# Head 0's rows sent inside SBUF, earlier first row maxima, expert layers ending in the loop's first steps, and experts chosen by VectorE and GpSimd together

**Profile.** One profiled execution on the slowest core, in us unless ns is written; L12 is line 12 of the kernel. 1 busy time (PEld: TensorE's weight loads), 2 busy tenths in 40 slices (PEclk: granted clock), 3 DMA queues, 4 the chain that ended last, 5 costly groups with the idle time before them and its releaser, 6 DMA issues.

```text
span 196.8 us, 4893 instructions; the slowest of 8 cores (196.3 to 196.8 us)
## 1 busy us (share of the span) xinstructions
PE 177.8 (90%) x1756; PEld 70.0 (36%) x1756; DVE 171.8 (87%) x223; ACT 158.5 (81%) x324; POOL 100.3 (51%) x238
## 2 busy tenths in 40 slices
PE   6998989998999999899999899998999998999960
PEld 6945733365323223232233223222322332322350
DVE  3698798999999999999999999999999999929150
ACT  3356443437999999999999999999999999999940
POOL 2780491987737385256518453953565184541020
PEclk9999999999999999999999999999999999999996
DMA  5911267130022111203120000000000000000001
GB/s 139 263 67 30 61 182 219 46 112 3 22 63 57 29 42 55 74 13 88 27 64 5 13 5 2 7 14 3 5 14 7 0 5 13 2 14 6 3 14 39
DMA packets 10222, 9.00 MB, mean 46 GB/s; under 512 B 3318, under 2 KB 9206, under 8 KB 10198
## 3 DMA queue, kind: packets, MB, share of 16 engines
q1 hardware_dynamic: 8006, 8.41, 14.8%
q0 software_dynamic: 2048, 0.15, 0.8%
q10 hardware_dynamic: 144, 0.13, 0.2%
HBM read 5.72 MB, written 2.23 MB: 40 GB/s over the span
## 4 chain that ended last, share of the span: by engine, by line
DVE 65%; PE 17%; issue 5%; ACT 5%; DMA 4%; SPq 1%; POOL 1%; ACTq 0%
DVE pmax L606 60%; ACT probs L748 4%; PE psO L944 4%; DMA x<-in_x 4%; PE psE L891 3%; PE psM L866 3%; PE psE L791 2%; PE psO L898 2%; PE psE L924 1%; DVE parts L551 1%; PE psE L806 1%; DVE xn L543 1%; DVE stats L534 1%; PE psM L924 1%; PE psO L891 1%
## 5 line engine op out<-in xcount | busy, mean ns | idle before, releaser
L606 DVE TENSOR_REDUCE pmax<-psM 128x1 f32<-128x1024 f32 x128 | 145.6, 1212 | 2.8 <-PE psM L866 2.5
L748 ACT ACTIVATE probs<-psE 128x512 f32<-128x512 f32 x244 | 128.0, 602 | 5.7 <-PE psE L924 4.2
L944 PE MATMUL psO<-probs,v_aug 128*26 128x256 f32 x1024 | 80.8, 388 | 2.0 <-ACT x L739 0.4
L924 PE MATMUL psE<-qM,kM 26*128 26x512 f16 x244 | 58.0, 383 | 0.5 <-ACT probs L748 0.5
L483 POOL DMA_DIRECT2D qM<-m_rows x64 | 35.8, 564 | 40.0 <-ACT m_rows L718 40.0
L866 PE MATMUL psM<-kM,qM 24*128 24x512 f16 x256 | 48.9, 384 | 7.0 <-DVE pmax L606 3.7
L866 PEld LDWEIGHTS psM<-kM,qM 24*128 24x128 f16 x256 | 12.1, 91 | 60.4 <-DVE pmax L606 50.0
L944 PEld LDWEIGHTS psO<-probs,v_aug 128*26 128x26 f32 x1024 | 19.4, 103 | 32.1 <-issue 25.1
L447 POOL TENSOR_SCALAR rowmax<-pmax 128x1 f32<-128x1 f32 x64 | 17.9, 286 | 16.4 <-DVE pmax L606 15.4
L924 PEld LDWEIGHTS psE<-qM,kM 26*128 26x128 f16 x244 | 17.1, 91 | 9.5 <-ACT probs L748 6.7
L473 POOL TENSOR_TENSOR amT<-x 26x256 f32<-26x256 f32 x12 | 8.6, 720 | 0.9
(11 more groups left out here) (135 smaller groups left out, 139.0 us busy)
## 6 DMA issues: line engine op xcount, KB each, us to landing
kM<-k_slots SPq DMA_DIRECT2D x32, 48.0 KB
qM<-q_slots SPq DMA_DIRECT2D x32, 48.0 KB
x<-in_x SPq DMA_DIRECT2D x4, 256.0 KB, 5.2
qM<-m_rows POOLq DMA_DIRECT2D x64, 2.0 KB, 1.7
k_slots<-parts SPq DMA_DIRECT2D x4, 224.0 KB, 2.9
w_ffn<-in_w_ffn SPq DMA_DIRECT2D x1, 834.0 KB, 9.0
k_slots<-parts SPq DMA_DIRECT2D x4, 112.0 KB, 3.0
w_end<-in_w_end SPq DMA_DIRECT2D x1, 258.0 KB, 3.0
```

The lines of the kernel that those rows point to most:

```text
L606: dve.tensor_reduce(pmax[:, h % 2, qt, c:c + 1], psM[:, m % 2, :, :], AX.XY, ALU.max).then_inc(m_done, 1)
L748: act.activation(probs[:, n % NPB, :], ring(n), ACT.Exp, scale=SCALE).then_inc(exp_done, 1)
L924: pe.matmul(ring(n), kM[rows, h, j * P:(j + 1) * P], qM[rows, h, :], start=True, stop=True).then_inc(scores_ready, 1)
L944: mm = pe.matmul(tiled(psO[32 * g:32 * g + VROWS, 0:HQ]), v_aug[:, key_tile(s, half), h // 2, w0:w0 + VROWS], share(probs[:, (2 * u + half ...
```

**Starting point.**

| What | Value |
|---|---|
| Time, median of 3 runs | 199.02 us (199.0 to 199.21) |
| The profiled execution: time, and span of its slowest core | 198.64 us, 196.8 us |
| Spans of the 8 cores | 196.3 to 196.8 us |
| TensorE, matmul | 177.8 us, 90% of the span |
| VectorE (DVE) | 171.8 us, 87% |
| ScalarE (ACT) | 158.5 us, 81% |
| GpSimd (POOL) | 100.3 us, 51% |
| Row maxima on VectorE (L606), 128 units | 145.6 us; 60% of the chain that ended last |
| Exponentials on ScalarE (L748), 256 in all | 134.9 us (128.0 and 6.9) |
| Keys' slots stored, from issue to landing | 2.9 and 3.0 us (median) |
| Rows of maxima sent within SBUF by GpSimd's queue, issue to landing | 1.7 us (median) |

**Computes.**

```python
def _layernorm(x, axis=-1, eps=1e-05):
    m = jnp.mean(x, axis=axis, keepdims=True)
    v = jnp.var(x, axis=axis, keepdims=True)
    return (x - m) / jnp.sqrt(v + eps)

# attention: x is (2, 2048, 128), h = 16, dh = 8
q = _split_heads(query @ q_w.T + q_b, h) / scale
k = _split_heads(query @ k_w.T + k_b, h)
v = _split_heads(query @ v_w.T + v_b, h)
scores = jnp.einsum('bhqd,bhkd->bhqk', q, k)
attn = jax.nn.softmax(scores.astype(jnp.float32), axis=-1).astype(query.dtype)
ctx = jnp.einsum('bhqk,bhkd->bhqd', attn, v)
out = ctx @ out_w.T + out_b

# experts: F = 512, E = 8, R = 16, TOP_K = 2
logits = jnp.einsum('bsd,ed->bse', hidden_states, gate_w) + gate_b
scores = jax.nn.softmax(logits, axis=-1)
top_v, top_i = jax.lax.top_k(scores, TOP_K)
val_sum = top_v.sum(axis=-1)
for e in range(E):
    gate = (top_i == e).sum(axis=-1) * val_sum
    inter = hidden_states @ wi.T + bi + (hidden_states @ lora_A[e].T) @ lora_B[e].T
    out = out + gate[..., None] * (relu(inter) @ wo.T + bo)

xn = _layernorm(x, axis=-1)
x = x + attention(xn) + experts(xn)
```

**Change tried.** Head 0's rows of `kM` and `qM` are copied from `parts` in SBUF by transfers of the SyncE and GpSimd queues, and do not go through DRAM; the stores and loads for the other heads follow. The low parts are one VectorE operation on `psM` and the high part, without the matmul by minus the identity. Three of four groups of V, the last projection and the choice of experts now stand among the first five units of maxima, and GpSimd does part of the choice's small operations. The last pieces of both expert layers go into the loop's steps 0 to 7, where before only two pieces were; products with V start in step 9 and catch up with two in every third step, for which `probs` has 26 buffers in place of 12. The diff, cut to its core:

```diff
-WARM, WARM_BEFORE, WARM_AGAIN = 18, 10, 3
-Y_STEP = 1
+WARM, WARM_BEFORE, WARM_AGAIN, WARM_ROWS = 18, 10, 3, 4
+LOOP_PIECES = {0: ("base", 3), 1: ("low_rank", 6), 2: ("low_rank", 7), 4: ("second", 0), 5: ("second", 1),
+               6: ("second", 2), 7: ("second", 3)}
+Y_STEP, FIRST_PRODUCTS, CATCH = 7, 9, 3
 TAIL = NSTEP - STEPS - LEAD + 2
...
-NPB = 12
+NPB = 26
...
+def product_steps():
+    at, u = {}, 0
+    for t in range(FIRST_PRODUCTS, NSTEP):
+        at[u], u = t, u + 1
+        if (t - FIRST_PRODUCTS) % CATCH == CATCH // 2 and t - u >= PV_LAG and u % (2 * STEPS) not in (0, 2 * STEPS - 1):
+            at[u], u = t, u + 1
+    return at
...
-        psKQ = [psM[:, g // 2, g % 2, :] for g in range(NG)] + [psO[:]]
+        psKQ = [psM[:, 0, 0, :], psM[:, 0, 1, :], psM[:, 1, 0, :], psO[:], psM[:, 1, 1, :]]
...
@@ -261,9 +298,10 @@
         odd_bank = [t[:, a:a + D] for t, a in ((psE[:, 2, :], 0), (psM[:, 1, 0, :], 0), (psO, 0), (psE[:, 2, :], 2 * D))]
-        EXPERTS = [("base", 1), ("fill", "am0"), ("fill", "am1"), ("low_rank", 0), ("low_rank", 1), ("base", 2),
-                   ("low_rank", 2), ("low_rank", 3), ("base", 3), ("low_rank", 4), ("low_rank", 5), ("low_rank", 6),
-                   ("low_rank", 7), ("second", 0), ("second", 1)]
+        PIECES = {1: (("fill", "v1"),), 2: (("fill", "v2"),), 3: (("fill", "v3"),), 4: (("base", 0), ("fill", "am0")),
+                  5: (("low_rank", 0),), 6: (("base", 1),), 7: (("low_rank", 1),), 8: (("fill", "am1"),), 9: (("low_rank", 2),),
+                  10: (("low_rank", 3),), 11: (("visit", 0),), 12: (("base", 2),), 13: (("low_rank", 4),), 15: (("low_rank", 5),)}
         bank_of, bank_after = ring_order()
...
+        def direct_k(queue, g, part, done=None):
+            at = ROWS * g
+            if part == 0:
+                queue.dma_start(kM[at:at + PAIR_ROWS, 0, :],
+                                parts[0:DH, g, 0:1, :].broadcast_to([DH, 2, G])).then_inc(done or k_direct[g // 2], 16)
+            else:
+                queue.dma_start(kM[at + PAIR_ROWS:at + DOTS, 0, :], parts[0:DH, g, 1, :]).then_inc(done or k_direct[g // 2], 16)
...
-            for n, g in enumerate(G_ORDER[:3]):
-                sp.wait_ge(lo_ready, n + 1)
-                store(g, 0)
-            place_k(0, 0)
-            place_q(0, 0)
-            place_k(1, 0)
-            for n, g in enumerate(G_ORDER[3:]):
-                sp.wait_ge(lo_ready, 3 + n + 1)
-                store(g, 0)
-            place_q(1, 0)
-            place_k(2, 0)
-            place_k(3, 0)
...
+            sp.wait_ge(hi_ready, 1)
+            direct_k(sp, 0, 0)
+            sp.wait_ge(hi_ready, 2)
+            direct_q(sp, 0, 0)
+            direct_q(sp, 1, 0)
+            sp.wait_ge(lo_ready, 2)
+            direct_q(sp, 0, 1)
+            sp.wait_ge(lo_ready, 3)
+            direct_k(sp, 1, 1)
+            sp.wait_ge(hi_ready, 4)
+            direct_k(sp, 2, 0)
+            store(0, 0)
+            store(NG, 0)
+            sp.wait_ge(lo_ready, 4)
+            direct_k(sp, 2, 1)
...
+            load_pair(0)
...
             load_pair(1)
+            for g in G_ORDER:
+                store(g, 1)
             load_w("w_end")
...
+            def inverse_deviation(g):
+                js = slice(g * GT, (g + 1) * GT)
+                pool.wait_ge(var_ready, g + 1)
+                if g >= 2:
+                    pool.tensor_tensor(var_eps[:, js], mv[:, js, 1], eps[:], ALU.add).then_inc(eps_added, 1)
+                    pool.wait_ge(eps_added, g - 1)
+                pool.tensor_tensor(rstd[:, js], var_eps[:, js], minus_half[:], ALU.pow).then_inc(rstd_ready, 1)
+            inverse_deviation(0)
+            pool.wait_ge(var_ready, 2)
+            pool.wait_ge(norms_read, 1)
+            pool.tensor_tensor(roots[:], bases[:], powers[:], ALU.pow).then_inc(rstd_ready, 1)
+            pool.wait_ge(rstd_ready, 2)
+            of_norm = of_norms(roots)
+            for i in range(2):
+                pool.tensor_scalar(factor[:, i:i + 1], of_norm[:, i, 0:1], of_norm[:, 1 - i, 1:2],
+                                   of_norm[:, i, 2:3], ALU.mult, ALU.min).then_inc(factors_ready, 1)
             inverse_deviation(2)
-            pool.tensor_copy(ident_h[:], ident[:]).then_inc(consts, 1)
             inverse_deviation(3)
-            for s in range(2):
-                pool.wait_ge(masks_ready, s + 1)
...
+            pool.wait_ge(lo_ready, 1)
+            direct_k(pool, 0, 1, k_pool)
+            pool.wait_ge(hi_ready, 3)
+            direct_k(pool, 1, 0, k_pool)
+            pool.wait_ge(lo_ready, 2)
+            direct_q(pool, 1, 1, q_pool)
+            bc = lambda a: a.unsqueeze(2).broadcast_to([P, GT, E])
+            ranks = rank_w[:].unsqueeze(1).broadcast_to([P, GT, E])
+            pool.wait_ge(bank_read, visit_no["ga1"] + 1)
+            pool.wait_ge(loaded["w_rows"], 16)
+            pool.tensor_tensor(gate[:], ga[:, :, 0:E], gate_row.unsqueeze(1).broadcast_to([P, GT, E]), ALU.add).then_inc(gate_ready, 1)
+            pool.wait_ge(mx_ready, 1)
+            pool.tensor_tensor(lg[:], gate[:], bc(mx[:]), ALU.subtract).then_inc(lg_ready, 1)
+            pool.wait_ge(q_pool, 16)
+            pool.wait_ge(q_direct, 16 * 3)
+            for g in (2, 3):
+                at, src = ROWS * g, ROWS * (g - 2)
+                pool.dma_start(qM[at:at + DOTS, 0, :], qM[src:src + DOTS, 0, :]).then_inc(q_pool, 16)
+            pool.wait_ge(rsm_ready, 1)
+            pool.tensor_tensor(sc[:], ex[:], bc(rsm[:]), ALU.mult).then_inc(sc_ready, 1)
+            pool.wait_ge(best_ready, 1)
+            pool.tensor_tensor(ranked[0][:], eq[:], ranks, ALU.mult).then_inc(ranks_ready, 1)
+            pool.wait_ge(masks_ready, 1)
...
+            take_rows(0)
+            pool.wait_ge(best_ready, 2)
+            pool.tensor_tensor(ranked[1][:], eq[:], ranks, ALU.mult).then_inc(ranks_ready, 1)
+            pool.tensor_tensor(vs[:], m1[:], m2[:], ALU.add).then_inc(vs_ready, 1)
+            pool.wait_ge(second_ready, 1)
+            pool.tensor_tensor(mask[1][:], second_mask[:], mask[0][:], ALU.subtract).then_inc(masks_ready, 1)
+            pool.wait_ge(masks_ready, 2)
+            take_rows(1)
             pool.wait_ge(vs_ready, 1)
...
+            send_rows(1)
             hidden(3)
-            cut(1)
             pool.wait_ge(xob_step, 2)
             pool.tensor_tensor(xob[:], xob[:], bo_tok[:], ALU.add).then_inc(xob_step, 1)
...
+                    then(ins)
+                    var = mv[:, g * GT:(g + 1) * GT, 1]
+                    ins = dve.tensor_scalar(bases[:, 0:GT] if g else var_eps[:, 0:GT], var, EPS, None, ALU.add)
                 ins.then_inc(var_ready, 1)
...
                     dve.wait_ge(scaled, 2)
-                dve.wait_ge(hi_taken, n + 1)
-                dve.tensor_scalar(parts[:, g, 1, :], psKQ[g], qb if g == NG else kb, None, ALU.add).then_inc(lo_ready, 1)
+                dve.wait_ge(hi_ready, n + 1)
+                dve.scalar_tensor_tensor(out=parts[:, g, 1, :], in0=psKQ[g], scalar=qb if g == NG else kb,
+                                         in1=parts[:, g, 0, :], op0=ALU.add, op1=ALU.subtract).then_inc(lo_ready, 1)
             dve.memset(zeros_bf[:], 0.0).then_inc(ones_set, 1)
             dve.memset(units[:], -MAX_UNIT).then_inc(ones_set, 1)
+            dve.memset(v_aug[:, :, :, V0 + VW:VODD + V0 + VW], 0.0).then_inc(v_zeroed, 1)
...
@@ -605,7 +679,49 @@
                     dve.wait_ge(rowmax_ready, GT * (h - 1))
                 dve.tensor_reduce(pmax[:, h % 2, qt, c:c + 1], psM[:, m % 2, :, :], AX.XY, ALU.max).then_inc(m_done, 1)
-            for m in range(NMAX):
+            def best_of(src, best, n):
+                dve.wait_ge(sc_ready, n)
+                then(dve.tensor_reduce(best[:], src[:], AX.X, ALU.max))
+                if n == 2:
+                    dve.wait_ge(ranks_ready, 1)
+                dve.tensor_tensor(eq[:], src[:], bc(best[:]), ALU.is_equal).then_inc(best_ready, 1)
+            def first_of(n):
+                dve.wait_ge(ranks_ready, n)
+                then(dve.tensor_reduce(wmax[:], ranked[n - 1][:], AX.X, ALU.max))
+                return ranked[n - 1][:], bc(wmax[:])
+            statistics(0)
+            statistics(1)
+            normalise(0)
+            statistics(2)
+            normalise(1)
+            statistics(3)
+            normalise(2)
+            low_part(0, 0)
+            low_part(NG, 1)
+            low_part(1, 2)
+            normalise(3)
+            low_part(2, 3)
+            dve.wait_ge(gate_ready, 1)
+            dve.tensor_reduce(mx[:], gate[:], AX.X, ALU.max).then_inc(mx_ready, 1)
+            maxima(0)
+            dve.wait_ge(ex_ready, 1)
+            then(dve.tensor_reduce(sm[:], ex[:], AX.X, ALU.add))
+            dve.reciprocal(rsm[:], sm[:]).then_inc(rsm_ready, 1)
+            maxima(1)
+            best_of(sc, m1, 1)
+            low_part(3, 4)
+            maxima(2)
```

(144 more changed lines are left out.)

189 lines of the change are left out of this document (67 added, 122 removed).

**Outcome.** Run time went up by 1.6%.

| | Before | After |
|---|---|---|
| Time, median of 4 runs | 199.08 us (199.0 to 199.21) | 202.4 us (201.88 to 204.95) |
| Ratio | 1 | 1.0158, 95% interval 1.012 to 1.0195 |
| The profiled execution: time, and span of its slowest core | 198.64 us, 196.8 us | 204.95 us, 203.1 us |
| Spans of the 8 cores in it | 196.3 to 196.8 us | 198.4 to 203.1 us |

The kernel is slower, and its time scatters over 3 us where it scattered over 0.2. Core 3, which kept its clock, is read here against core 3 of before. The maxima's line is now L680.

A forecast was written before the change was run, and what follows sets the result against it. The prediction took VectorE as the bound from the first maxima on. It summed -3 us from the start, about -2 from work and stalls removed and +3 given back to -2 us: 197.0 us, between 194.6 and 199.6 us.

The forecast's parts named there:

- VectorE is the bound, so the end moves with its effective start: From the first maxima on: VectorE, about 1.13 us a unit, sets the end if TensorE and ScalarE keep up.
- The start gains 2 to 3.5 us: First five units: unit 5 starts near 28 us where it started near 30, not the 6 us the first unit shows.
- Given back: 3 us: Among the first units and in the loop: V and experts beside earlier maxima, with longer early steps and catch-up, cost +3 us.
- 2 us for the pieces: Seven early loop steps: a piece of about 1.1 us replaces a product of 0.56, some 0.3 us each over the step.
- 1 to 2 for the catch-up: Loop: seven added products of 0.56 us, of which the slack of 1.3 in 20 us takes less than half.
- Five dropped matmuls and 1.4 us of stalls: about -2 us: Work and stalls removed: five matmuls, about 2 us, and 1.4 us by which units waited for TensorE; summed as about -2.
- -3, -2 and +3 us: The forecast's sum: -3 from the start, about -2 from work and stalls removed, +3 given back, making -2 us.
- The way to the other side: Loop's first 30 steps: pieces, catch-up, late rows stall VectorE by 5 us, time 200.5 us; slower by over 0.2%: chance 0.16.

**Why the prediction was wrong.**

**The main cause.** The change moves 5.4 us of TensorE's work (three groups of V, one projection, one expert piece) from ahead of the first maxima to behind them and adds 2.2 us of dummy matmuls. (The row maxima are counted in units, 128 on VectorE in all; unit 16 is issued in the loop's first step, and steps are counted from 0.) From unit 0 to unit 48 TensorE is busy for 61.26 us in place of 53.80, in a stretch that grew from 56.8 to 64.4 us. In the loop's first 30 steps TensorE, not VectorE, sets the pace in most steps. With all work in place, head 0's key transfers put ahead of the query stores, and the bulk stores held until head 0's rows of maxima had landed, the kernel took 200.87 us against 202.4, and 1.0083 times before in place of 1.0158. So 1.0 to 1.5 us of a loss of some 3 us were late transfers; the other 1.7 us are TensorE's surplus, net of the earlier start: from unit 16 to unit 48 of that kernel it is busy for 40.22 of 40.92 us, where it was for 34.50 of 36.98. One part of that surplus, the seven second products of the catch-up, is worth 1.1 us by the time of a run that cut them to 8 columns on top of the reordering (199.74 us). With the loop's expert pieces and the dummies cut to half as well, which leaves work out, the one execution in ten in which every core kept its clock took 198.09 us, 1.0 us less than before: without the surplus the early start pays.

**"VectorE is the bound, so the end moves with its effective start."** This is the step that failed. It holds from unit 48 on, at 1.13 us a unit in both kernels. It was extended to the first units and the first loop steps, where TensorE was busy for 5.00 of 5 us. The time from 17.66 us, the end of the low part, to the first maximum at 24.50 was read as a wait for DRAM, filled by VectorE's small operations. The chain says that TensorE was making V (2.68 us) right up to the first unit's scores. The semaphores in the trace have head 0's keys and queries landed by 23.83 us, 0.3 us before V ended, so V stood in the shadow of that wait, and for a start 5 us earlier both had to go. TensorE was not idle, and the sum has no term for V and the projection that now stand behind the first unit.

**"The start gains 2 to 3.5 us."** Right in size: the first unit came 5.13 us earlier on core 3, 2.66 us were left at unit 5 and 2.45 at unit 16. Right also on what takes half of it back, as VectorE was busy for 8.04 of the 8.22 us between units 0 and 5. But the gain was put down to the transfer and the low parts; by the chain it rested as much on moving V behind the first unit.

**"Given back: 3 us."** Too small, and the terms, 2 us for the pieces and 1 to 2 for the catch-up, add up to 3 to 4. On core 3 of the changed kernel units 16 to 48 took 41.94 us in place of 36.98, so 5.0 us; with the transfers reordered, 40.92, so 3.9 us. Of the terms, the catch-up was sized well: 1.1 to 1.3 us measured. Each piece was forecast at some 0.3 us over the step, and the steps at 1.41 us show 0.28. Missing were the two dummy groups, which took a step each to 1.41 us or more, and ScalarE: step 2 took 1.97 us, and in the run with the transfers reordered its piece waits on the chain of core 3 for ScalarE's relu (`hs`), which stands behind an exponential:

```profile
43.56 0.59 ACT probs L872
44.15 0.64 ACT hs L841
44.79 0.14 issue
44.92 1.10 PE psO L1003 x2
```

**"Five dropped matmuls and 1.4 us of stalls: about -2 us."** This term did not come, and its parts, 2 and 1.4 us, were summed to about 2. The dropped matmuls stood ahead of the first unit, so their 2 us are part of the earlier start and not beside it; and VectorE's idle time before a unit, for want of scores, rose from 2.5 us (6 times) to 6.0 us (18 times) up to unit 48. So the forecast's -3, -2 and +3 us were -2.45, nothing and +5.0 on core 3: 2.5 us later in place of 2 us earlier.

**Late transfers and the clock were not in the sum.** The only duration that the forecast had for a transfer within SBUF was the median of the maxima's rows, 1.7 us. On core 5 head 0's rows of maxima took 3.84 us beside the bulk stores, TensorE stood still for 0.86 us and then ran eleven microseconds at a mean granted clock of 0.53. In a run with the bulk stores held, one core waited 2.18 us for keys queued behind a store and then had a clock of 0.50 for 3.4 us. The Trainium skill, "TensorE: Matmul & The Clock Gate", section "HAM oscillation — how this bites in real kernels", tells of a kernel whose TensorE falls to the lower clock after each wait for a transfer and starts the next work there; these two cores agree, but the fall is not certain: in the execution of the second, two other cores waited 2.15 and 2.37 us for the same keys and kept their clock. The time is that of the slowest core, so a wait that strikes one core in an execution is paid in full.

**The way to the other side was the outcome.** It had pieces, catch-up and late rows stalling VectorE by 5 us, more than the start gained, with 200.5 us as the time. On core 3 these steps cost 5.0 us against a lead of 2.45, which makes 201.6 us; three of four executions took 201.88 to 202.91, and the fourth, with the clock fall of core 5, 204.95. The cause is the one that it names, though the two dummy groups, which it doesn't, are in the 5.0 too.

What stays open: the 5.4 us of moved work are about what the first unit had gained (5.13 us), and the 2.2 us of dummy matmuls about what is lost at unit 48 (2.51 us). They were not taken out alone. A run without them, with the first expert layer ahead of the loop again, was no faster (201.86 us in the trace, 2.65 us late at unit 48 on core 1), and in other executions of it the mean clock of some cores was 0.96 to 0.98. So what the change would be worth without them, and whether it would keep its clock, is not known.

**What to carry to other kernels.**

Before a wait of one engine is called time to be won, look in the chain at what the others do in it: in the 6.1 us up to 24.1 us, ahead of the first maxima, TensorE was busy for 5.88, and the work came back behind the start. Add up the bounding engine's busy time between two fixed points before and after a move; with a fixed order and two buffers ahead, every step costs the larger of the two engines' work, and a light step doesn't pay for a heavy one. A transfer that starts a stage stands ahead of bulk stores in its queue: that order, with the bulk stores held until the first rows had landed, was worth 1.0 to 1.5 us and most of the scatter.

**What the runs showed of the hardware.**

- Taking TensorE's work away made the kernel slower: with seven pieces nearly empty it took 209.09 us against 202.4, since all cores ran 17 to 24 us at the lower clock.
- The gap isn't the whole story of the clock. With pieces halved and transfers in time, core 5 had TensorE busy for 2.00 of 2.00 us and then a mean granted clock of 0.51 over 14 us, while core 1 with the same program and 1.97 of 2.00 kept 1.00; the longest gap of either in the 25 us before was 0.77 us. Idle stretches alone don't part the two; what did was not found.
- A wait of TensorE for a transfer was followed by a lower clock on one core (2.18 us, then a mean of 0.50 over 3.4 us) and not on two others of the same execution (2.15 and 2.37 us).
- The issue of two stores by SyncE took 0.89 us in one execution and 2.32 us in another, on the same core of a program that differs by one later wait; the first key transfer behind them was issued at 20.86 us in the one and at 23.07 in the other.
- GpSimd's power of 10 columns took 1.99 us where the two of 4 and 6 columns had taken 1.03 and 1.32 us: one call in place of two saved 0.36 us.
